# One expert pass, all table values loaded into registers at its head

## The chip, the cores and the metric

The kernel runs on one core of a Trainium2 chip. The metric is the device time of one execution in microseconds (us); the median of three runs of the kernel before is 662.95 us (661.61 to 663.0).

## The reference

The input x has 4 sequences of 1024 tokens with 128 features. A feed-forward block, a linear attention and the same feed-forward block again are added to it:

```python
x = x + 0.5 * ffn(layernorm(x))
x = x + attn(layernorm(x))
x = x + 0.5 * ffn(layernorm(x))
```

The feed-forward block has a shared expert (128 to 128 features, gelu, 128 to 128) and 31 experts of the same size, of which each token takes the 3 with the largest router probability, weighed with it:

```python
aff = softmax(x @ Wr + br)
vals, idx = top_k(aff, 3)
gates = sum(one_hot(idx, 31) * vals[..., None], axis=-2)
routed = sum over e: gates[..., e] * (gelu(x @ W1[e] + B1[e]) @ W2[e] + B2[e])
ffn(x) = gelu(x @ ws1 + bs1) @ ws2 + bs2 + routed + x
```

The attention has 16 heads of 8 features; for each token it needs running sums over the sequence of the products of k and v: out = q . cumsum(k v) / q . cumsum(k).

## The kernel before

The 4096 tokens are two groups of 16 tiles of 128 tokens, so the two feed-forward blocks are four passes q = 0 to 3, two groups each. For every pass, `route(q)` on VectorE finds each token's three experts and the slot of each (token, expert) pair in a list sorted by expert. That list is padded to 78 tiles of 128 rows, each tile of one expert. A tile's expert numbers are packed three to an integer, and the 26 integers of a group lie in `expert_tab`. The order of the work is written out by hand, one program per engine, with semaphores between them.

POOL moves rows by indirect DMA: 48 scatters for a pass (L462, 16 tiles times 3 choices, `xs_rows<-xn`) put the normalized tokens into their slots, 48 gathers (L475, `y_tok<-ys_rows`) fetch the experts' results back. POOL's program is one fixed sequence: scatter 0, scatter 1, gather 0; then the outer products of the attention (L488), with gather 1 and scatter 2 between them; scatter 3, gather 2, gather 3. The first gather of a pass waits until all results of that pass are stored, and scatter 3 waits for `slots` from `route(3)`.

A pass itself is 26 chunks of three tiles, and in it the engines work as a pipeline:
- SP's queue loads a chunk (L385, `xs_in<-xs_rows`), up to three ahead; a pass starts with all scatters of its group landed.
- TensorE transposes it (L869), VectorE copies the transposed chunk from the bank to `xsT` (L1239, `turned`).
- VectorE copies the three experts' weights from the table `experts` into a ring of four (L1233, `weights`). The expert's number is in a register, which comes from `expert_tab` by a load instruction of VectorE's sequencer (L1223).
- TensorE multiplies (L889), ScalarE applies gelu (L628, `hT`), TensorE multiplies again (L876), ScalarE copies the result out and stores it (L514, L614, `ys_rows<-ys_out`).

VectorE prepares weights and `xsT` one chunk ahead of TensorE. In pass 1, from chunk 10 on, VectorE also adds the first gathered rows to x and normalizes them for the attention, in pieces between chunks.

On every engine the chunks run in `chunk_steps`: the first and last ones are written out and the middle is a hardware loop of four chunks a turn (4, 2, 5 and 5 turns in passes 0 to 3; in pass 1 the last 16 chunks are written out). VectorE loads the table values in pieces within these steps: 2 values at chunk 0, 1 at chunk 1, then 4 every fourth chunk (in the loop by a register offset) and 3 at the end.

After pass 1, `attend(0)` projects the first tiles on TensorE (L726), ScalarE makes the features, POOL makes an outer product per tile (L488), TensorE makes running sums of it (L911) and VectorE weighs and reduces them (L1351, L1355). At its end, each gathered choice is added to x by VectorE (L1273) and the output is stored.

Of the kernel before, what the change touches and what calls it, by code (L numbers as in the profile page):

```python
# [20 lines left out]
def macaron_kernel(nc, x_in, qkv_w, qkv_b, out_w, out_b, ws1, bs1, ws2, bs2,  # L21
# [16 lines left out]
    E, _, F = we1.shape  # L38
# [13 lines left out]
    CH = 3  # L52
    CHUNKS = SLOT_TILES // CH
    RING = 4
    RP = 32
    W_COLS = 2 * F + 1
    ID_BITS = 5
# [16 lines left out]
    with ExitStack() as ctx:  # L74
# [915 lines left out]
        def _(dve):  # L990
# [224 lines left out]
            def run_experts(q):  # L1215

                g = q % GROUPS

                def expert_ids_of(c, n, i):

                    at = g * CHUNKS + c
                    at = slice(at, at + n) if isinstance(i, int) else bass.ds(i * RING + at, n)
                    _, packed = nc.values_load_multi_w_load_instructions(  # L1223
                        expert_tab[0:1, at], engines=(mybir.EngineType.DVE,), min_val=0,
                        max_val=2 ** (ID_BITS * CH) - 1,
                        skip_runtime_bounds_check_because="each of the CH numbers in a value is at most E - 1")
                    return {c + k: [((v >> (ID_BITS * u)) & (2 ** ID_BITS - 1)).with_bounds(min_val=0, max_val=E - 1)
                                    for u in range(CH)] for k, v in enumerate(packed)}

                def weights(C, i):  # L1230
                    wait_chunks(dve, y_done, C - RING + 1, i)
                    for u, e in enumerate(ids[C - q * CHUNKS]):
                        ins = dve.tensor_copy(w_ring[:, C % RING, u:u + 1, :], experts[:, bass.ds(e, 1), :])  # L1233
                    ins.then_inc(weights_copied, 1)

                def turned(C, i):
                    wait_chunks(dve, xs_transposed, C + 1, i)
                    wait_chunks(dve, h_done, C - 1, i)
                    dve.tensor_copy(xsT[:, C % 2, :], bank[C % 2][:, 0:CH * P]).then_inc(xsT_ready, 1)  # L1239

                ids = {}

                def step(C, i, head, tail):

                    c = C - q * CHUNKS
                    if c < 2 or (c - 2) % RING == 0:
                        a, b = (0, 2) if c == 0 else (2, 3) if c == 1 else (c + 1, min(c + 1 + RING, CHUNKS))
                        ids.update(expert_ids_of(a, b - a, i))
                    if head:
                        weights(C, i)  # L1250
                        turned(C, i)
                    if not tail:
                        weights(C + 1, i)
                        turned(C + 1, i)
                    k = c - (CHUNKS - 4 * RING)
                    if q == 1 and 0 <= k < 2 * TOPK:
                        if k % 2 == 0 and k:
                            dve.wait_ge(dve_step, quad_step[0])
                        quad_step[0] = mark(add_choice(0, 0, k // 2, (2 * (k % 2), 2 * (k % 2) + 1)))
                    elif q == 1 and k >= 2 * TOPK:  # L1260
                        k -= 2 * TOPK
                        for k in (TOPK,) if k == 0 else range(TOPK - 1 + 2 * k, TOPK + 1 + 2 * k):
                            if k < QUAD_STAGES:
                                quad_stage(0, 0, k)

                if q == 0:
                    dve.wait_ge(experts_loaded, 16 * N_EXPERT_W)
                chunk_steps(dve, q, step)

            def add_tiles(q, j, k, tiles):  # L1270

# [165 lines left out]
```

## Time and profile before

| what | value |
|---|---|
| median of 3 runs | 662.95 us |
| the profiled execution's own time | 662.26 us |
| its span | 660.5 us |
| TensorE busy | 471.0 us (71%) |
| VectorE busy | 469.6 us (71%) |
| ScalarE busy | 246.8 us (37%) |
| POOL busy | 460.9 us (70%) |
| pass 0, first to last matmul of a chunk, about | 107 to 155 us |
| pass 1 | 168 to 218 us |
| attention of both groups, with the routing for passes 2 and 3 | 218 to 468 us |
| pass 2 | 471 to 520 us |
| pass 3 | 532 to 581 us |

The profile is of one execution. Times in it are us from the span's start. Register instructions, waits and the table loads are work of an engine's sequencer (a q behind the engine's name, as DVEq) and don't count as busy time of the engine. A row of a timeline gives start, length, engine, line of the kernel, operation and operands, and in brackets the idle time before it with what ended it. "issue" there means that the profile shows no event that the engine waited for.

### The profile page before, as it was taken

The numbers are of one execution on the slowest core, as the hardware profiler recorded it, in microseconds if no ns is written. First come the engines' busy times: TensorE is split into PE (matmuls) and PEld (weight loads), VectorE is DVE, ScalarE is ACT, GpSimd is POOL, SyncE is SP. The second block draws the span as 40 slices with busy tenths as digits, with TensorE's granted clock in tenths as the row PEclk, the third lists the DMA queues.
The fourth block names the chain that finished last, engine by engine and source line by source line (L and its number), as shares of the span: only waits on it lengthen the run. The fifth ranks groups of instructions, "written<-read, shape, count | busy, mean of one in ns | idle before, by whom it ended". The sixth has DMA issues, their size and how long they took to land.

```text
span 660.5 us, 11436 instructions
## 1 busy us (share of the span) xinstructions
PE 471.0 (71%) x2877; PEld 374.8 (57%) x2877; DVE 469.6 (71%) x1646; ACT 246.8 (37%) x713; POOL 460.9 (70%) x441
## 2 busy tenths in 40 slices
PE   3938705993899698897757889974599479988000
PEld 3636605993898355464634456563599479976000
DVE  6893934664588499999899999978667246723951
ACT  3404202763476533142423143341266446733000
POOL 3067777777777647686777668874677777777773
PEclk9985866998799698899659898975699879999555
DMA  6999215994798300000110000012299479831331
GB/s 185 305 308 290 69 48 161 271 262 132 213 274 235 94 8 23 20 27 22 48 49 20 20 25 25 29 45 79 84 266 264 149 196 270 249 108 52 111 98 50
DMA packets 125872, 85.62 MB, mean 130 GB/s; under 512 B 10270, under 2 KB 117186, under 8 KB 125826
## 3 DMA queue, kind: packets, MB, share of 16 engines
q1 hardware_dynamic: 71938, 39.45, 20.4%
q0 software_dynamic: 12288, 25.19, 13.4%
q10 hardware_dynamic: 41600, 20.45, 11.1%
q8 instruction: 18, 0.29, 0.2%
q14 instruction: 28, 0.23, 0.1%
HBM read 39.70 MB, written 45.35 MB: 129 GB/s over the span
## 4 chain that ended last, share of the span: by engine, by line
PE 29%; POOL 26%; DVE 23%; issue 13%; DVEq 4%; ACT 2%; DMA 2%; POOLq 0%; ACTq 0%; SPq 0%
POOL y_tok L475 14%; POOL xs_rows L462 9%; PE bank L911 6%; PE bank L889 6%; PE bank L876 5%; DVE x L1273 3%; POOL w_ring L488 3%; PE bank L869 3%; DVE hot_slots L1351 3%; DVEq L1223 2%; DVE num_den L1355 2%; PE bank L726 2%; DVE xsT L1239 1%; DVE top_id L1130 1%; DVE group_stats L1017 1%
## 5 line engine op out<-in xcount | busy, mean ns | idle before, releaser
L462 POOL DMA_INDIRECT xs_rows<-xn,slots x192 | 196.5, 1023 | 97.7 <-issue 55.2
L475 POOL DMA_INDIRECT y_tok<-ys_rows,slots x192 | 189.5, 987 | 56.5 <-issue 54.6
L628 ACT ACTIVATE hT<-bank,w_ring 128x128 f32<-128x128 f32 x312 | 91.8, 365 | 129.8 <-PE bank L889 125.1
L1233 DVE COPY w_ring<-experts 128x257 f32 x312 | 83.8, 310 | 35.8 <-issue 19.2
L889 PE MATMUL bank<-xsT,w_ring 128*128 128x128 f32 x624 | 94.3, 290 | 13.4 <-DVE xsT L1239 13.3
L1239 DVE COPY xsT<-bank 128x384 f32<-128x384 f32 x104 | 57.3, 551 | 61.1 <-PE bank L869 60.8
L488 POOL TENSOR_TENSOR w_ring<-qk,v_aug 128x1152 f32<-128x1152 f32 x32 | 69.5, 2172 | 36.1 <-DVE hot_slots L1351 27.5
L889 PEld LDWEIGHTS bank<-xsT,w_ring 128*128 128x128 f32 x624 | 83.1, 203 | 18.4 <-DVE xsT L1239 18.2
L876 PE MATMUL bank<-w_ring,hT 128*128 128x128 f32 x624 | 89.1, 280 | 1.2 <-ACT hT L628 1.2
L869 PE MATMUL bank<-ident,xs_in 128*128 128x128 f32 x312 | 54.7, 289 | 46.2 <-DMA xs_in<-xs_rows 33.9
L911 PE MATMUL bank<-w_ring,tri 128*128 128x360 f32 (+1 forms) x192 | 74.9, 530 | 10.9 <-POOL w_ring L488 10.6
L876 PEld LDWEIGHTS bank<-w_ring,hT 128*128 128x128 f32 x624 | 80.2, 196 | 2.0 <-ACT hT L628 2.0
L869 PEld LDWEIGHTS bank<-ident,xs_in 128*128 128x128 f32 x312 | 40.3, 151 | 47.2 <-issue 46.4
L1273 DVE SCALAR_TENSOR_TENSOR x<-y_tok,half_gate,x 128x128 f32<-128x128 f32 x192 | 55.3, 346 | 16.3 <-DMA y_tok<-ys_rows,slots 15.4
L1351 DVE TENSOR_TENSOR hot_slots<-bank,qk 128x360 f32<-128x360 f32 (+1 forms) x96 | 50.2, 551 | 13.1 <-PE bank L911 11.2
L514 ACT ACTIVATE ys_out<-bank 128x384 f32<-128x384 f32 (+1 forms) x112 | 56.6, 505 | 7.4 <-PE bank L715 3.8
L911 PEld LDWEIGHTS bank<-w_ring,tri 128*128 128x128 f32 x192 | 36.0, 201 | 34.3 <-issue 14.2
L1355 DVE TENSOR_REDUCE num_den<-hot_slots 128x144 f32<-128x1152 f32 x32 | 43.3, 1353 | 1.1
L514 ACT ACTIVATE q_oT<-bank 128x256 f32<-128x256 f32 (+1 forms) x34 | 12.6, 371 | 73.5 <-PE bank L937 67.9
L746 PE MATMUL bank<-ident,xn 128*128 128x128 f32 x80 | 17.3, 381 | 26.2 <-DVE xn L1062 21.9
L726 PE MATMUL bank<-attn_wT,ys_out 128*128 128x384 f32 x64 | 29.2, 540 | 2.1 <-ACT ys_out L514 1.4
L746 PEld LDWEIGHTS bank<-ident,xn 128*128 128x128 f32 x80 | 13.9, 203 | 27.6 <-issue 11.7
(155 smaller groups left out, 687.7 us busy)
## 6 DMA issues: line engine op xcount, KB each, us to landing
xs_in<-xs_rows SPq DMA_DIRECT2D x104, 192.0 KB
ys_rows<-ys_out ACTq DMA_DIRECT2D x104, 192.0 KB
xs_rows<-ys_out SPq DMA_DIRECT2D x2, 4992.0 KB, 26.1
xs_rows<-xn,slots POOLq DMA_INDIRECT x192, 2.3
y_tok<-ys_rows,slots POOLq DMA_INDIRECT x192, 2.5
out_dram<-x SPq DMA_DIRECT2D x7, 256.0 KB, 2.4
x<-in_L_attn_x_dram SPq DMA_DIRECT2D x2, 512.0 KB, 4.6
out_dram<-x SPq DMA_DIRECT2D x4, 64.0 KB, 1.6
```

The lines of the kernel that those rows point to most:

```text
L462: pool.indirect_dma_start(xs_rows[g], bass.IndirectOffsetOnAxis(slots[:, n, k:k + 1], 0), xn[:, n, :], None).then_inc(xs_scattered[g], 16)
L475: pool.indirect_dma_start(y_tok[:, g * GT + t, k, :], None, ys_rows[g], bass.IndirectOffsetOnAxis(slots[:, g * GT + t, k:k + 1], 0)).then_ ...
L488: pool.tensor_tensor(kv[:, n % 2, :, :, :], k.unsqueeze(2).broadcast_to([P, HEADS, HA, HD]), v_aug[:, n % 2, :, :].unsqueeze(3).broadcast_ ...
L514: return act.activation(dst, src, ACT.Copy)
L628: ins = act.activation(hT[:, C % 2, u * P:(u + 1) * P], bank[2 + C % 2][:, u * P:(u + 1) * P], ACT.Gelu, bias=w_ring[:, C % RING, u, 2 * F ...
L869: ins = pe.transpose(bank[C % 2][:, u * P:(u + 1) * P], xs_in[:, r, u, :], ident[:])
L876: ins = pe.matmul(bank[4 + C % 2][:, u * P:(u + 1) * P], hT[:, C % 2, u * P:(u + 1) * P], w_ring[:, C % RING, u, F:2 * F], start=True, sto ...
L889: ins = pe.matmul(bank[2 + C % 2][:, u * P:(u + 1) * P], w_ring[:, C % RING, u, 0:F], xsT[:, C % 2, u * P:(u + 1) * P], start=True, stop=True)
L911: pe.matmul(bank[2 + c][:, 0:(b - a) * HA * HD], tri[:], kv[:, n % 2, a:b, :, :].rearrange("p h e d -> p (h e d)"), start=True, stop=True) ...
L1233: ins = dve.tensor_copy(w_ring[:, C % RING, u:u + 1, :], experts[:, bass.ds(e, 1), :])
L1273: ins = dve.scalar_tensor_tensor(out=x[:, t, :], in0=y_tok[:, t, k, :], scalar=half_gate[:, t, k:k + 1], in1=x[:, t, :], op0=ALU.mult, op1 ...
L1351: dve.tensor_tensor(weighed[:, a:b, :, :], s, qh[:, a:b, :].unsqueeze(2).broadcast_to([P, b - a, HA, HD]), ALU.mult).then_inc(sums_read, 1)
```

## The change

VectorE's part of a pass loads all 26 values of `expert_tab` in one call ahead of its first step, in pass 0 also ahead of the wait for the experts' weights. The loads within the steps go. `chunk_steps` is no longer used by VectorE: its 26 steps are written out, so it has no loop, and the waits of a step have constants in them in place of registers. The other engines keep their loops. What is copied, in which order, and which semaphores are waited for and raised is as before.

```diff
--- before.py
+++ after.py
@@ -1216,16 +1216,14 @@
 
                 g = q % GROUPS
 
-                def expert_ids_of(c, n, i):
-
-                    at = g * CHUNKS + c
-                    at = slice(at, at + n) if isinstance(i, int) else bass.ds(i * RING + at, n)
+                def expert_ids_of(lo, hi):
+
                     _, packed = nc.values_load_multi_w_load_instructions(
-                        expert_tab[0:1, at], engines=(mybir.EngineType.DVE,), min_val=0,
+                        expert_tab[0:1, g * CHUNKS + lo:g * CHUNKS + hi], engines=(mybir.EngineType.DVE,), min_val=0,
                         max_val=2 ** (ID_BITS * CH) - 1,
                         skip_runtime_bounds_check_because="each of the CH numbers in a value is at most E - 1")
-                    return {c + k: [((v >> (ID_BITS * u)) & (2 ** ID_BITS - 1)).with_bounds(min_val=0, max_val=E - 1)
-                                    for u in range(CH)] for k, v in enumerate(packed)}
+                    return [[((v >> (ID_BITS * u)) & (2 ** ID_BITS - 1)).with_bounds(min_val=0, max_val=E - 1)
+                             for u in range(CH)] for v in packed]
 
                 def weights(C, i):
                     wait_chunks(dve, y_done, C - RING + 1, i)
@@ -1238,14 +1236,11 @@
                     wait_chunks(dve, h_done, C - 1, i)
                     dve.tensor_copy(xsT[:, C % 2, :], bank[C % 2][:, 0:CH * P]).then_inc(xsT_ready, 1)
 
-                ids = {}
+                ids = expert_ids_of(0, CHUNKS)
 
                 def step(C, i, head, tail):
 
                     c = C - q * CHUNKS
-                    if c < 2 or (c - 2) % RING == 0:
-                        a, b = (0, 2) if c == 0 else (2, 3) if c == 1 else (c + 1, min(c + 1 + RING, CHUNKS))
-                        ids.update(expert_ids_of(a, b - a, i))
                     if head:
                         weights(C, i)
                         turned(C, i)
@@ -1265,7 +1260,8 @@
 
                 if q == 0:
                     dve.wait_ge(experts_loaded, 16 * N_EXPERT_W)
-                chunk_steps(dve, q, step)
+                for c in range(CHUNKS):
+                    step(q * CHUNKS + c, 0, c == 0, c == CHUNKS - 1)
 
             def add_tiles(q, j, k, tiles):
 
```

## Rows read from the trace of the kernel before

**Rows 1.** Chain of waits, whole span: shares of the span by line

```profile
by line: POOL y_tok L475 14.1%; issue 12.9%; POOL xs_rows L462 8.7%; PE bank L911 6.3%; PE bank L889 6.2%; PE bank L876 5.0%; DVE x L1273 3.0%; POOL w_ring L488 3.0%; PE bank L869 2.7%; DVE hot_slots L1351 2.5%; DVEq L1223 2.4%; DVE num_den
```

**Rows 2.** POOL by line, 465:528, 528:590, 590:653: count, busy us, mean ns, idle

```profile
L462 POOL DMA_INDIRECT xs_rows<-xn,slots x48 | 48.0, 1000 | 24.4 <-issue 14.3 <-DVE slots L1183 10.1
...
L475 POOL DMA_INDIRECT y_tok<-ys_rows,slots x48 | 47.8, 995 | 14.6 <-issue 14.3 <-DMA ys_rows<-ys_out 0.3
...
L475 POOL DMA_INDIRECT y_tok<-ys_rows,slots x49 | 48.5, 990 | 14.9 <-issue 14.9
```

**Rows 3.** Timeline of POOL: start us, length us, instruction [idle before <- releaser]

```profile
528.10 0.97 POOL L475 DMA_INDIRECT y_tok<-ys_rows,slots  x1 [0.30 <-issue]
...
585.53 0.94 POOL L475 DMA_INDIRECT y_tok<-ys_rows,slots  x1 [0.30 <-DMA ys_rows<-ys_out]
...
590.52 0.94 POOL L475 DMA_INDIRECT y_tok<-ys_rows,slots  x1 [0.30 <-issue]
```

**Rows 4.** Chain of waits in order of time, 516:530; start, us, what

```profile
520.52 2.20 DMA ys_rows<-ys_out
```

**Rows 5.** Groups by line, POOL, 163.5 to 225.58

```profile
L475 POOL DMA_INDIRECT y_tok<-ys_rows,slots x48 | 47.2, 984 | 14.6 <-issue 14.6
```

**Rows 6.** Timeline of POOL at the first gathers and the start of the attention

```profile
163.99 0.98 POOL L475 DMA_INDIRECT y_tok<-ys_rows,slots  x1 [0.30 <-issue]
...
224.62 0.95 POOL L475 DMA_INDIRECT y_tok<-ys_rows,slots  x1 [0.30 <-issue]
225.59 2.18 POOL L488 TENSOR_TENSOR w_ring<-qk,v_aug 128x1152 f32<-128x1152 f32 x1
```

**Rows 7.** Waits of VectorE in passes 0, 1, 3: total us, times, longest us

```profile
DVE xsT L1239 <- PE bank L869: 22.1, 12, 17.7
...
DVE xsT L1239 <- PE bank L869: 13.6, 7, 11.0
...
DVE xsT L1239 <- PE bank L869: 20.0, 13, 15.0
```

**Rows 8.** Timeline of TensorE at the start of pass 2

```profile
471.12 1.65 PE L889 MATMUL bank<-xsT,w_ring 128*128 128x128 f32 x6 [6.79 <-DVE xsT L1239]
```

**Rows 9.** Waits of TensorE for VectorE in passes 0, 1, 2, 3

```profile
PE bank L889 <- DVE xsT L1239: 1.4, 4, 0.4
...
PE bank L889 <- DVE xsT L1239: 2.0, 4, 0.9
...
PE bank L889 <- DVE xsT L1239: 8.4, 5, 6.8
...
PE bank L889 <- DVE xsT L1239: 1.5, 3, 0.6
```

**Rows 10.** Instructions of line 1223: ns min/median/max; all, at 109.5, at 468.6

```profile
L1223 DVEq TENSOR_LOAD <-expert_tab x32: 308/1145/1754, 86.9 to 573.1; - x32
...
L1223 DVEq TENSOR_LOAD <-expert_tab x1: 977/977/977, 109.5 to 109.5; - x1
...
L1223 DVEq TENSOR_LOAD <-expert_tab x1: 535/535/535, 468.6 to 468.6; - x1
```

**Rows 11.** Timeline of TensorE at the start of the attention

```profile
226.16 1.65 PE L726 MATMUL bank<-attn_wT,ys_out 128*128 128x384 f32 x2 [0.37 <-ACT q_oT L514]
...
228.16 3.57 PE L911 MATMUL bank<-w_ring,tri 128*128 128x432 f32 x6
```

**Rows 12.** Stretches: busy us PE, PEld, DVE, ACT, POOL; granted clock; DMA

```profile
228.00:229.00 1.00, 1.00 (x2) 0.50 (x2) 0.00 (x0) 0.73 (x3) 0.00 (x0) 0.50 0.00 0
...
231.00:232.00 1.00, 1.00 (x6) 0.78 (x5) 0.77 (x2) 0.00 (x0) 1.00 (x1) 1.00 0.00 0
```

**Rows 13.** Groups by line, POOL, 152.7:156.3, 190.2:199.2, 200:225.5

```profile
L462 POOL DMA_INDIRECT xs_rows<-xn,slots x2 | 2.9, 1468 | 0.6 <-issue 0.6
...
L475 POOL DMA_INDIRECT y_tok<-ys_rows,slots x7 | 7.9, 1134 | 2.1 <-issue 2.1
...
L475 POOL DMA_INDIRECT y_tok<-ys_rows,slots x21 | 20.1, 958 | 6.4 <-issue 6.4
```

## The prediction

> **What bounds the kernel now.** The first view to read is the chain of waits: it puts 2.4% of the span, some 16 us, on the table loads (DVEq L1223) [rows 1]. The chain follows one thread back, so the second question is which engine never stops beside it. That is POOL. From 465.5 its stream is 48 scatters of pass 3, 48 gathers of group 0 and 48 of group 1: the groups of both stretches have no idle time but the 0.3 us between two moves (14.3 us for 48), apart from the 10.1 us before the first scatter [rows 2]. The gathers of pass 2 start at 528.10, those of pass 3 at 590.52, and the last store of pass 2, which the first of these had to await, landed at 520.52 + 2.20 = 522.72, 5.4 us earlier [rows 3, 4]. After the last gather only adds and the output follow. So from 465.5 to the end POOL sets the time, though the chain goes through pass 2 instead.
>
> The same holds ahead of the attention. 48 gathers run from 163.99 without a gap longer than 0.3 us (14.6 us in all) and the first outer product, POOL's next instruction, begins at 225.59, at the end of the last gather (224.62 + 0.95) [rows 5, 6]. Passes 0 and 1 of the experts run beside that stream. Pass 0 waits for its tokens in front (VectorE idle 17.7 us in one piece), pass 1 for scatter 1 (11.0 us), pass 3 for scatter 3 (15.0 us) [rows 7]. Only pass 2 starts on VectorE's word: TensorE's first matmul waits 6.79 us for xsT [rows 8].
>
> The third view is who waits inside the passes. TensorE waits for VectorE 1.4, 2.0, 8.4 and 1.5 us in passes 0 to 3 [rows 9]; of the 8.4 the 6.8 is the start, so 1.6 lies between chunks. This is all that VectorE's stalls cost TensorE, far less than the durations of the loads.
>
> **The change, part by part.**
>
> *Loads removed.* Each pass had 8 loads (2, 1, five of 4 and one of 3 values), 32 in all, 308 to 1754 ns with a median of 1145 [rows 10]. Gone with them are the stalls between chunks. By rows 9 that can shorten a pass by at most 1.4, 2.0, 1.6 and 1.5 us, because next TensorE itself is the bound of a chunk.
>
> *Loads added.* 26 values at the head of each pass. No row has more than 4 values in one load. One value took 308 ns, four took 977 where the memory was quiet and up to 1754 in the middle of a pass [rows 10]. From the quiet pair one value more is (977 - 308) / 3 = 223 ns, and 26 are 308 + 25 x 223 = 5.9 us. The ends: 4 to a load at 977 (6.5 loads) is 6.4 us, 26 loads of 308 are 8.0, all at the rate of the slowest (1754 / 4 = 438) 11.4. Less than 4 us needs values cheaper than any row. I take 5.9, because the 2 values at the head of pass 2, the one place where it counts, took 535 ns, the quiet rate (308 + 223) [rows 10].
>
> The Trainium skill has two rules here. "DMA: Bandwidth & Descriptors", section "Latency and other measured facts", gives a tensor load a floor of about 600 ns and says that compilers load four at a time to spread it; by it the seven loads saved in a pass would be worth an estimated 4.2 us to VectorE; the trace's 308 ns for a single value is under that floor, and TensorE feels 1.6 us of it. "Runtime: NRT & Kernel Launch", section "Instruction fetch mechanics", says that a register costs about 200 ns even when many are loaded at once, which speaks against the change; the trace's 223 ns agrees. By the page 26 values would be an estimated 5.2 us, 0.7 under mine.
>
> *Where the long load lies.* Nothing is queued behind it but the pass's own copies (L1233, L1239); who waits for these is TensorE. Pass 0: 5.9 (or 11.4) us beside 17.7 of idling. Pass 1: VectorE stood idle 11.0 us after having loaded 2 values and copied; the extra 5.9 - 0.5 = 5.4 fits, the extra 10.9 just fits. Pass 3: 15.0, fits at either end. Pass 2: exposed, the first matmul is 5.4 us later (10.9 at the worst).
>
> *The loop written out.* The branch, the loop counter and the register waits go, as many instructions are issued per chunk otherwise; the shifts and masks are at L1233, where they are used, and stay there. Bounds: a gain is within rows 9, a loss would need issue slower than in the written-out tail that pass 1 already has. I take 0.
>
> **The sum, stage by stage.**
> Passes 0 and 1: 1.4 and 2.0 us earlier, behind POOL: 0. Start of the attention: the outer product stays at 225.59 and ends at 225.59 + 2.18 = 227.77. TensorE's next step, the running sums, began at 228.16, because the second projection was in front of it [rows 6, 11]. With pass 1 two microseconds shorter that projection is out of the way; of the 228.16 - 227.77 = 0.39 us the hand-over between the engines takes a part, and I count half as gain, 0.2 us. What is late next is POOL. Everything after it shifts by this 0.2.
> Pass 2: + 5.4 - 1.6 = + 3.8; its last store lands at 526.5 instead of 522.7. The gathers need it by 528.10 less the 0.3 of a dispatch, 527.8: covered, with 1.3 us to spare. Pass 3: start set by scatter 3, its stores 1.5 us earlier, and POOL (which saw them by 585.53 and needed them at 590.5 [rows 3]) takes no notice.
> Sum: - 0.2 us against this execution's 662.26 (span 660.5, 1.76 around it), so 662.1. This execution is 0.7 under the median of the runs, 662.95; against that I say 662.7.
>
> **The rivals.**
> *A, no change to be seen (0.62):* the sum above, 662.7. Against it: the 1.3 us of cover in pass 2 is thin.
> *B, slower, the 26 values don't go in one quiet load and pass 2 reaches the gathers (0.14):* the place is the head of pass 2, the price is the lateness beyond 5.1 us (527.8 - 522.7). It decides from 5.1 + 1.6 = 6.7 us more than now, that is a load of 7.2 us or 277 ns a value. With single loads (8.0) the end is 0.8 later, at 330 ns (8.6) 1.4, at the worst rate (11.4) 4.2: 667. For it: loads of up to 1.75 us in the middle of passes [rows 10]. Against it: the quiet 535 ns at that place.
> *C, slower, TensorE's clock (0.08):* at the start of the attention the granted clock stood at half (0.50, 1.2 GHz) and at full only from about 231 [rows 12]. If projections that come 2 us earlier leave TensorE idle before the running sums, the rise may come later; the next projection would lose half of the 1.65 us that one took at half clock, and the six running sums up to half of their 3.57 [rows 11], 0.8 to 2.6 us together. I say + 1.5: 664.2.
> *D, faster, POOL's streams end earlier (0.16):* moves are stretched where VectorE works on a few things: two scatters of 1468 ns beside the bias split and seven gathers of 1134 against 958 later [rows 13], in all 1.0 + 1.2 us. If VectorE's new timing spares them, the 2.0 us of pass 1 come through: 660.9. Against it: those instructions of VectorE are the same. The chain's 16 us at face value would be on this side too; against that stand [rows 5, 9].
>
> **How the numbers follow.** About 0.2% (1.3 us) can be told from no change. A gives no change but for 0.02 on either end, B slower 0.12, C slower 0.05, D faster 0.13, and no change in what is left of each: faster 0.15, same 0.66, slower 0.19. The range goes from D's 660.9 to a B of middling size (330 to 370 ns a value) and C, 665.0.
>
> **What would show it.** Right: loads of 5 to 7 us at four heads of passes; TensorE's waits for xsT between chunks near zero; the first matmul of pass 2 at about 476.5; POOL's gathers without a new gap; the first outer product still at the end of the gathers. Wrong: a gap of POOL before the gathers of pass 2, a load beyond 7.2 us there, an outer product before 225, or a clock that rises more than 1 us later against the running sums.

## The result, and the profile after

The changed kernel takes 659.38 us (median of 8 runs, 658.62 to 661.67) against 662.86 us of the kernel before in the same comparison (8 runs, 661.25 to 663.57): a ratio of 0.9949, 95% interval 0.9933 to 0.9965. It is faster by about 3.5 us. A second comparison gave 661.15 (12 runs) against 662.69 (35 runs), 0.9966, interval 0.9947 to 0.9984: 1.5 us. Forecast was 662.7, in a range of 660.9 to 665.0.

The profiled execution took 660.82 us, its span is 659.1. The first view after is again the chain of waits by line:

```profile
POOL y_tok L475 15%; POOL xs_rows L462 10%; PE bank L889 9%; PE bank L876 8%; PE bank L911 5%; PE bank L869 4%; DVE num_den L1351 3%; DVE hot_slots L1347 3%; DVE x L1269 3%; POOL w_ring L488 3%; DVE top_id L1130 1%; DVE group_stats L1017 1%
```

The table loads, 2.4% or 16 us of the chain before [rows 1], are gone from it, and the kernel is 3.5 us faster, not 16: the chain, which follows one thread, now has more of its length on L889 and L876 (9% and 8%; before 6.2% and 5.0%). Where the time really went is read from POOL, whose stream is cut here where its next piece of work begins. "changed again" is a second profile of the changed kernel.

| stretch of POOL's stream, us | before | after | changed again |
|---|---|---|---|
| span's start to first scatter | 35.30 | 37.35 | 37.42 |
| scatter 0 | 66.63 | 66.56 | 66.61 |
| scatter 1 | 62.05 | 61.89 | 62.05 |
| gather 0, beside pass 1 | 61.60 | 60.60 | 60.55 |
| first to 17th outer product | 118.50 | 117.68 | 117.71 |
| 17th outer product to scatter 3 | 121.38 | 121.20 | 121.25 |
| scatter 3, beside pass 2 | 62.64 | 62.26 | 62.53 |
| gather 2, beside pass 3 | 62.41 | 61.73 | 61.57 |
| gather 3 | 61.86 | 61.66 | 61.78 |
| last gather to the end | 8.14 | 8.15 | 8.15 |

Two lines carry most of it in both profiles: 1.0 us in the gathers beside pass 1 and 0.8 us in the first half of the attention; 0.7 to 0.8 us lies in gather 2. Against them stands the first line, 2.05 us longer. TensorE worked the first route longer at half clock in these executions. The same two multiplications in the timeline of TensorE, before and then after:

```profile
27.12 1.10 PE L807 MATMUL bank<-xnT,ws_sb 128*128 128x512 f32 x2 [0.69 <-ACT sharedT L604]
```

```profile
27.17 2.05 PE L807 MATMUL bank<-xnT,ws_sb 128*128 128x512 f32 x2 [0.54 <-ACT sharedT L604]
```

No instruction of the change has run by then (the first load is at 88.9). Of the 14 profiles of this study 5 start late (37.1 to 37.4): three of the six with the whole change, two of the eight others. It is one reason why executions of one kernel lie some microseconds apart. Without it the profiled execution would be 3.5 us shorter than the one before, as much as lies between the first comparison's medians.

**The gathers of pass 0.** POOL by line, the 48 gathers, to be held against [rows 5]:

```profile
L475 POOL DMA_INDIRECT y_tok<-ys_rows,slots x48 | 46.2, 963 | 14.6 <-issue 14.6
```

As many moves, as many dispatches (14.6 us in both), but 46.2 us of work in place of 47.2. The timeline of POOL in the middle of pass 1 shows which, first before, then after (start, length):

```profile
190.53 1.17 POOL L475 DMA_INDIRECT y_tok<-ys_rows,slots  x1 [0.30 <-issue]
192.01 1.30 POOL L475 DMA_INDIRECT y_tok<-ys_rows,slots  x1 [0.30 <-issue]
193.61 1.29 POOL L475 DMA_INDIRECT y_tok<-ys_rows,slots  x1 [0.30 <-issue]
195.21 1.09 POOL L475 DMA_INDIRECT y_tok<-ys_rows,slots  x1 [0.30 <-issue]
...
197.85 1.20 POOL L475 DMA_INDIRECT y_tok<-ys_rows,slots  x1 [0.30 <-issue]
```

```profile
191.05 0.94 POOL L475 DMA_INDIRECT y_tok<-ys_rows,slots  x1 [0.30 <-issue]
192.30 1.02 POOL L475 DMA_INDIRECT y_tok<-ys_rows,slots  x1 [0.30 <-issue]
193.63 1.29 POOL L475 DMA_INDIRECT y_tok<-ys_rows,slots  x1 [0.30 <-issue]
195.22 0.94 POOL L475 DMA_INDIRECT y_tok<-ys_rows,slots  x1 [0.30 <-issue]
196.47 0.94 POOL L475 DMA_INDIRECT y_tok<-ys_rows,slots  x1 [0.31 <-issue]
197.72 0.94 POOL L475 DMA_INDIRECT y_tok<-ys_rows,slots  x1 [0.31 <-issue]
```

Beside them VectorE adds gathered rows to x in pairs; its timeline before, then one pair after:

```profile
191.28 0.59 DVE L1273 SCALAR_TENSOR_TENSOR x<-y_tok,half_gate,x 128x128 f32<-128x128 f32 x2
192.88 0.59 DVE L1273 SCALAR_TENSOR_TENSOR x<-y_tok,half_gate,x 128x128 f32<-128x128 f32 x2
194.47 0.59 DVE L1273 SCALAR_TENSOR_TENSOR x<-y_tok,half_gate,x 128x128 f32<-128x128 f32 x2
```

```profile
191.24 0.60 DVE L1269 SCALAR_TENSOR_TENSOR x<-y_tok,half_gate,x 128x128 f32<-128x128 f32 x2
```

A pair comes every 1.60 us, and a stretched gather with its dispatch lasts 1.30 + 0.30 = 1.60 us. Before, the pairs began 0.75, 0.87, 0.86 and 0.90 us behind the start of four gathers in a row, near their ends, and these four are stretched; the fifth, at 197.85, has a pair at its start and copies of weights at its end. After, the pairs start at 189.49, 191.24, 192.90, 194.50, 196.16 and 197.91, and only the one at 194.50 begins so near a gather's end (0.87 us) and stretches it, to 1.29 us. A pair that falls elsewhere costs little or nothing: the one at 191.24 lies wholly inside the gather at 191.05, which takes 0.94 us.

**Pass 1.** The window of pass 1, before and then after (length, busy time and count of TensorE, its weight loads, VectorE, ScalarE, POOL; then granted clock, DMA share, GB/s):

```profile
167.50:217.60 50.10, 47.67 (x390) 46.00 (x390) 39.72 (x145) 32.53 (x103) 38.23 (x39) 0.95 0.85 238
```

```profile
169.40:216.00 46.60, 46.24 (x390) 45.63 (x390) 40.27 (x145) 32.60 (x103) 35.42 (x37) 0.94 0.91 254
```

TensorE's waits for xsT, 2.0 us before [rows 9], are gone, and its 390 matmuls take 1.4 us less busy time as well. The pass is 3.4 us shorter, not 2.0. At its end TensorE transposes the first q and k of the attention; what releases this releases POOL's first outer product too. Its row after (before: 225.34):

```profile
223.97 0.45 PE L935 MATMUL bank<-ident,qk 128*128 128x128 f32 x1 [1.04 <-ACT qk L547]
```

Counted from the end of scatter 1, this transposition stood at +61.66 before and the gathers were done at +61.88: two streams that end together. After, it is +58.47 and +60.88.

**The attention.** Windows of before, where the granted clock fell to half (1.2 GHz) twice within the first half of the attention, and windows at the same distances from the first outer product after:

```profile
251.40:254.80 3.40, 3.40 (x9) 1.94 (x8) 3.15 (x16) 0.00 (x0) 2.16 (x3) 0.50 0.13 39
...
275.30:278.70 3.40, 3.40 (x9) 2.18 (x8) 3.18 (x15) 0.00 (x0) 2.20 (x3) 0.50 0.14 39
```

```profile
252.20:255.60 3.40, 3.40 (x15) 1.94 (x14) 3.26 (x17) 0.38 (x1) 2.16 (x3) 1.00 0.16 39
...
276.10:279.50 3.40, 3.16 (x15) 1.81 (x13) 3.29 (x10) 0.59 (x3) 2.50 (x2) 1.00 0.16 39
```

TensorE has 9 matmuls in such a window at half clock and 15 at full. From the first outer product, the fourth began at +14.27 before and +14.37 after, the eighth at +38.33 and +37.76, the twelfth at +61.84 and +60.66: 0.6 to 0.7 us goes at each of these two places. The other profiles bear it out. From the fourth to the twelfth product it is 46.3 us in the eight of the 14 profiles without either fall, 46.8 and 47.1 in the two with one, and 47.5 to 47.6 in the four with both. TensorE's busy time does not tell the two kernels apart: it was busy for 17.2 of the 20.4 us from the rise of the clock to the first fall before, and for 16.4 of the 19.5 us up to the same place after.

**The loads.** The loads of the four passes, each by itself (minimum, median and maximum are one):

```profile
L1221 DVEq TENSOR_LOAD <-expert_tab x1: 2316/2316/2316, 88.9 to 88.9; - x1
...
L1221 DVEq TENSOR_LOAD <-expert_tab x1: 6997/6997/6997, 154.6 to 154.6; - x1
...
L1221 DVEq TENSOR_LOAD <-expert_tab x1: 2140/2140/2140, 468.5 to 468.5; - x1
...
L1221 DVEq TENSOR_LOAD <-expert_tab x1: 8154/8154/8154, 514.9 to 514.9; - x1
```

### The profile page after: what moved, and what is told of

The parts are those of the page before. It is cut to its first block, busy times and chain, and to the rows that moved or that the text cites. A ratio compares the mean times of both kernels' runs of the same rounds, so it can differ in the third digit from the quotient of the medians.

```text
span 659.1 us, 11258 instructions
## 1 busy us (share of the span) xinstructions
PE 465.9 (71%) x2877; PEld 372.8 (57%) x2877; DVE 466.5 (71%) x1645; ACT 246.9 (37%) x713; POOL 459.0 (70%) x441
## 4 chain that ended last, share of the span: by engine, by line
PE 32%; POOL 27%; DVE 24%; issue 10%; DMA 3%; ACT 2%; DVEq 0%; POOLq 0%; ACTq 0%; SPq 0%
POOL y_tok L475 15%; POOL xs_rows L462 10%; PE bank L889 9%; PE bank L876 8%; PE bank L911 5%; PE bank L869 4%; DVE num_den L1351 3%; DVE hot_slots L1347 3%; DVE x L1269 3%; POOL w_ring L488 3%; DVE top_id L1130 1%; DVE group_stats L1017 1%; DMA ys_rows<-ys_out 1%; DMA xs_in<-xs_rows 1%; DVE quad_stats L1017 1%
## 5 line engine op out<-in xcount | busy, mean ns | idle before, releaser
L889 PE MATMUL bank<-xsT,w_ring 128*128 128x128 f32 x624 | 92.8, 288 | 7.4 <-DVE xsT L1237 7.3
L1231 DVE COPY w_ring<-experts 128x257 f32 x312 | 80.5, 306 | 20.4 <-issue 20.0
L869 PE MATMUL bank<-ident,xs_in 128*128 128x128 f32 x312 | 55.3, 292 | 49.3 <-DMA xs_in<-xs_rows 34.4
L876 PE MATMUL bank<-w_ring,hT 128*128 128x128 f32 x624 | 88.4, 278 | 1.2 <-ACT hT L628 1.2
L889 PEld LDWEIGHTS bank<-xsT,w_ring 128*128 128x128 f32 x624 | 83.5, 204 | 8.6 <-DVE xsT L1237 8.6
L911 PE MATMUL bank<-w_ring,tri 128*128 128x360 f32 (+1 forms) x192 | 73.2, 520 | 15.0 <-POOL w_ring L488 14.8
L876 PEld LDWEIGHTS bank<-w_ring,hT 128*128 128x128 f32 x624 | 79.6, 195 | 2.0 <-ACT hT L628 2.0
L1347 DVE TENSOR_TENSOR hot_slots<-bank,qk 128x360 f32<-128x360 f32 (+1 forms) x96 | 49.4, 550 | 16.4 <-PE bank L911 15.5
```

What stands on the lines that cost most here:

```text
L869: ins = pe.transpose(bank[C % 2][:, u * P:(u + 1) * P], xs_in[:, r, u, :], ident[:])
L876: ins = pe.matmul(bank[4 + C % 2][:, u * P:(u + 1) * P], hT[:, C % 2, u * P:(u + 1) * P], w_ring[:, C % RING, u, F:2 * F], start=True, sto ...
L889: ins = pe.matmul(bank[2 + C % 2][:, u * P:(u + 1) * P], w_ring[:, C % RING, u, 0:F], xsT[:, C % 2, u * P:(u + 1) * P], start=True, stop=True)
L911: pe.matmul(bank[2 + c][:, 0:(b - a) * HA * HD], tri[:], kv[:, n % 2, a:b, :, :].rearrange("p h e d -> p (h e d)"), start=True, stop=True) ...
L1347: dve.tensor_tensor(weighed[:, a:b, :, :], s, qh[:, a:b, :].unsqueeze(2).broadcast_to([P, b - a, HA, HD]), ALU.mult).then_inc(sums_read, 1)
```

## The experiments

Three theories at first: the loop that was written out; the stalls of the loads in pass 1; the other passes. After the first four kernels the question was by which way pass 1 brings its gain.

**The steps written out, loads in their old pieces.**

```diff
-                chunk_steps(dve, q, step)
+                for c in range(CHUNKS):
+                    step(q * CHUNKS + c, 0, c == 0, c == CHUNKS - 1)
```

> VectorE's 26 steps are written out, the table loads stay in pieces where they were (2, 1, 4, 4, 4, 4, 4, 3 values). Theory 1 (the gain of the whole change, 3.5 us, comes through POOL's stream: its moves are stretched less by VectorE's work in pass 1 and at the end, and the attention follows): the loads still stall VectorE by 1 to 2 us every fourth chunk, so its adds of pass 1 stay packed as before; POOL's gathers of pass 0 take 61.6 us as before, total between 0 and -1 us. Theory 2 (the loop itself, its branch and register waits, is what costs): -3 us or more. Theory 3 (the loads on the chain of waits): within 0.5 us of the kernel before.

Measured: 663.13 us (12 runs), 1.0007 of before, interval 0.9986 to 1.0027. The loop itself gives nothing that can be told. Its profile has pass 1 shorter by 0.9 us (transposition at +60.75) and gathers as long as before (+61.85).

**The change in pass 1 alone, and in all passes but pass 1.**

```diff
+            def run_experts(q):
+                (run_experts_after if q in (1,) else run_experts_before)(q)
```

The second has `(0, 2, 3)` for `(1,)`.

> The whole change in pass 1 alone. Theory 1: the gathers of pass 0 beside pass 1 take 60.6 instead of 61.6 us and the first half of the attention 117.7 instead of 118.5, so about -1.8 us (-0.8 to -2.8). If each pass gave its share of removed stalls, -0.9 us. If the gain lies at the end of the kernel (passes 2 and 3), 0.

> The whole change in passes 0, 2 and 3 alone. Theory 1: scatter 3 and the gathers beside and behind passes 2 and 3 become shorter by 0.4 + 0.7 + 0.2 us and scatter 1 beside pass 0 by 0.2, so about -1.5 us (-0.5 to -2.5). If each pass gave its share, -2.6 us. If all of the gain is in pass 1 and the attention behind it, 0.

Measured: pass 1 alone 661.5 us, 0.9967 (0.995 to 0.9983); all the others 662.43, 0.999 (0.9972 to 1.0008). Some two thirds of the gain or more sit in pass 1 (0.33% of 0.34 to 0.51%); what the others give can't be told from nothing, nor from the 1.5 us of theory 1. The way is not shown by this profile, which is of the longest execution of its 12 (664.85 us): its gathers took 61.1 us and the first half of the attention 119.3, where theory 1 expected 60.6 and 117.7.

**Loads of other sizes, at the head of pass 0 of the changed kernel.**

```diff
+                if q == 0:
+                    for i, n in enumerate((1, 2, 3, 4, 5, 6, 8, 12, 13, 16, 20)):
+                        dve.tensor_copy(scrap[:, i:i + 1], zero_row[:, bass.ds(expert_ids_of(0, n)[n - 1][0], 1)])
```

> The changed kernel, and at the head of pass 0, where VectorE idles some 16 us, loads of 1, 2, 3, 4, 5, 6, 8, 12, 13, 16 and 20 values, each with a copy of one column behind it. If a load costs 308 ns and 223 ns for each further value, as in the forecast, 20 values take 4.5 us; if there is a cheaper way above some size, as 2.1 to 2.3 us for 26 values in the quiet heads of passes 0 and 2 suggest, the row of sizes shows a step or another slope. Total within 0.5 us of the changed kernel, since the head of pass 0 waits for POOL's scatters anyway; later by 5 us or more if it doesn't.

Measured: 659.87 us, 0.9954 (0.9935 to 0.9973): the extra loads put the load of 26 some 12 us later and cost nothing that can be told, so the head of pass 0 is as hidden as forecast. Loads of 2 and 3 values (533 and 746 ns, in one row), of 4, of 26 in pass 0 and of 26 in pass 1:

```profile
L1222 DVEq TENSOR_LOAD <-expert_tab x2: 533/640/746, 87.8 to 88.5; - x2
...
L1222 DVEq TENSOR_LOAD <-expert_tab x1: 394/394/394, 89.5 to 89.5; - x1
...
L1222 DVEq TENSOR_LOAD <-expert_tab x1: 2140/2140/2140, 98.8 to 98.8; - x1
...
L1222 DVEq TENSOR_LOAD <-expert_tab x1: 7094/7094/7094, 152.8 to 152.8; - x1
```

Four values are cheaper than three. The four begin at the first value of the table; counted from there, a multiple of four values is a multiple of 16 bytes. The kernel before loaded its fours from the values 3, 7, 11 and so on, and the group of passes 1 and 3 begins at value 26, which is no multiple of four either. That made the next three.

**Pieces aligned: the kernel before, rows 32 apart, beginning at value 1, so that each four begins at a multiple of four.**

```diff
+    TAB, TAB_AT = 32, 1
-                    at = g * CHUNKS + c
+                    at = g * TAB + TAB_AT + c
```

> The kernel before, loop and pieces kept, but the two rows of the table of experts are 32 values apart and begin at value 1, so that every piece of four begins at a multiple of four. Theory 1 (the loads of four cost 1 to 1.75 us only because they begin off a multiple of four, and what the change gives is their stalls): a load of four takes 0.4 to 0.6 us, TensorE's waits for xsT between chunks are mostly gone, the gathers of pass 0 beside pass 1 end about 1 us earlier, and the time falls by 2 to 3.5 us, as in the changed kernel, to about 660. Theory 2 (what counts is that the loads are out of the steps altogether, or that pass 1's steps have another cadence): loads as short, but under 1 us of gain. Theory 3 (a load costs by the number of values wherever it begins): loads of four stay at 1 to 1.75 us and the time at 663.

Measured: 661.84 us, 0.9987 (0.997 to 1.0003). The loads from 109 us on in pass 0, here and then in the kernel before:

```profile
L1224 DVEq TENSOR_LOAD <-expert_tab x5: 342/352/416, 109.6 to 137.0; - x5
```

```profile
L1223 DVEq TENSOR_LOAD <-expert_tab x4: 977/1626/1647, 109.5 to 132.1; - x4
```

The loads of four fell to a quarter, TensorE's waits for xsT in pass 1 to 0.6 us, and the transposition came at +58.96. The gathers stayed at +61.84, three of them at 1223, 1294 and 1312 ns. So the first half of theory 1 holds and its second half doesn't: stalls that go don't by themselves spare the gathers. The time is between the two theories, and its interval reaches no change.

**The changed kernel with both rows aligned.**

```diff
+    TAB, TAB_AT = 32, 0
-                        expert_tab[0:1, g * CHUNKS + lo:g * CHUNKS + hi], engines=(mybir.EngineType.DVE,), min_val=0,
+                        expert_tab[0:1, g * TAB + TAB_AT + lo:g * TAB + TAB_AT + hi], engines=(mybir.EngineType.DVE,), min_val=0,
```

> The changed kernel with the two rows of the table 32 values apart instead of 26, so that both begin at a multiple of four. Theory 1 (loads that begin off a multiple of four go value by value): the loads of passes 1 and 3 take 2.1 to 2.5 us instead of 7.0 and 8.2, like those of passes 0 and 2; since both were hidden, in 11.0 and 15.0 us of idling, the time stays at 659.4, within 0.5. Theory 2 (the loads in passes 1 and 3 are slow because DMAs and POOL are busy then): they stay at 7 to 8 us. If the time falls by 1 us or more, pass 1's load was not hidden.

Measured: 660.46 us, 0.996 (0.9942 to 0.9979). The loads of passes 1 and 3:

```profile
L1222 DVEq TENSOR_LOAD <-expert_tab x1: 3556/3556/3556, 151.6 to 151.6; - x1
...
L1222 DVEq TENSOR_LOAD <-expert_tab x1: 2997/2997/2997, 512.1 to 512.1; - x1
```

They are half and a third as long as in the changed kernel, most of the way to 2.1 us, and the time doesn't fall: pass 1's and pass 3's loads were hidden. And here the gathers of pass 0 are as long as in the kernel before (four of 1292 to 1312 ns, done at +62.09). Which gathers are hit is a matter of rhythm, and a shift of the load at the head goes with another one. The kernel is still 0.4% faster than the one before, so the shorter gathers are not needed for a gain of that size; in its profile the attention is 1.0 us shorter, as in the changed kernel. Three of the four long gathers have a pair of adds at their end. The fourth has three copies of weights there and no add:

```profile
197.39 1.31 POOL L476 DMA_INDIRECT y_tok<-ys_rows,slots  x1 [0.31 <-issue]
...
197.91 0.68 DVE L1232 COPY w_ring<-experts 128x257 f32 x3
```

**Six loads of 26 at the head of pass 2 of the changed kernel.**

```diff
+                for i in range(5 if q == 2 else 0):
+                    dve.tensor_copy(scrap[:, i:i + 1], zero_row[:, bass.ds(expert_ids_of(0, CHUNKS)[i][0], 1)])
```

> The changed kernel with five more loads of 26 values at the head of pass 2, each followed by a copy of one column so that it can't be dropped. Each should take about what that head's load took in the changed kernel (2.14 us), so the first matmul of pass 2 comes about 10.7 us later, at about 483. In the changed kernel the last store of pass 2 landed at 520.9 and POOL's first gather of pass 2, which began at 527.5, could take it as late as about 527.2: 6.3 us to spare. Theory 1 (the prediction's cover holds: pass 2 lies behind scatter 3 until it is later than that): POOL gets a gap of about 4.4 us ahead of the gathers of pass 2 and the time is about 4.4 us above the changed kernel's, some 664. Theory 2 (pass 2 itself sets the time, as the chain of waits reads): all 10.7 us come through, some 670. Theory 3 (the cover is larger than worked out, the gathers wait for something else): no gap, 659 to 660.

Measured: 667.31 us, 1.0059 (1.0038 to 1.008), 6 to 8 us over the changed kernel's two medians. POOL's timeline:

```profile
524.12 0.96 POOL L463 DMA_INDIRECT xs_rows<-xn,slots  x1 [0.30 <-issue]
533.78 1.09 POOL L476 DMA_INDIRECT y_tok<-ys_rows,slots  x1 [8.71 <-DMA ys_rows<-ys_out]
```

Theory 1's gap is there, twice as wide as expected. Two rows of the timeline of all engines tell why:

```profile
526.41 5.10 SPq L386 DMA_DIRECT2D xs_in<-xs_rows  x6
...
528.25 0.38 ACTq L615 DMA_DIRECT2D ys_rows<-ys_out  x1
```

The last store was issued 9.0 us later than in the changed kernel (519.28), as the 9.8 us of later first matmul lead one to expect, but it landed only some 5 us after its issue, not 1.65. By then SP's queue loads six chunks of pass 3. That these loads hold the store up is read from the rows, not tried. The place is covered as the prediction says, and once the cover is used up it costs more than the lateness left over: the cover was put at 6.3 us, so 9.8 us of lateness leave 3.5, and the gap is 8.7.

**The adds of pass 1 replaced by sums over a bank, in the kernel before** (the twelve adds are left out of the computation). The first form sums 256 columns, the second 160.

```diff
-                        quad_step[0] = mark(add_choice(0, 0, k // 2, (2 * (k % 2), 2 * (k % 2) + 1)))
+                        if k == 0:
+                            dve.wait_ge(y_gathered[0], 16 * 4 * TOPK)
+                        for v in range(2):
+                            ins = dve.tensor_reduce(scrap[:, 2 * k + v:2 * k + v + 1], bank[7][:, 0:256], AXX, ALU.add)
+                        quad_step[0] = mark(ins)
```

> The kernel before with the twelve adds of gathered rows to x in the middle of pass 1 left out, and in the place of each a sum over 256 columns of a PSUM bank into one column (about as long, one input, and no row of x or of the gathered rows read). Steps, loads and stalls are the kernel before's. Theory 1 (POOL's moves beside pass 1 are stretched where an add of VectorE with two inputs from SBUF falls on them): the five gathers of 1087 to 1300 ns between 190 and 198 become about 950 ns, the 48 gathers of pass 0 take about 60.4 us instead of 61.6, and the time falls by at least 1 us, to about 662 or below. Theory 2 (they are stretched by the memory traffic of the pass, or by DMA): the stretched gathers stay, and the time stays at 663.

> As adds_as_bank_sums (kernel before, twelve adds of pass 1 left out), but each add is replaced by a sum over 160 columns, so that a pair takes about as long as the pair of adds (0.59 us) and not longer (0.74). Counted from the end of the last scatter of pass 1, the kernel before had its gathers done at +61.88 and the transposition that the first outer product waits for at +61.66. Theory 1 (two covers, both must go: gathers and pass 1 end together before the attention): gathers done at about +60.9, transposition still at about +61.7, first outer product at about +61.7, time 663.0, no change that can be measured. Theory 2 (the gathers alone set the attention's start): first outer product at +60.9, time about 662.

Measured: 662.99 us, 0.9999 (0.9981 to 1.0016), and 662.63, 0.9998 (0.9979 to 1.0017). In the first form the gathers beside the sums, POOL by line over 188.0 to 199.5, and then POOL's start of the attention in the timeline:

```profile
L476 POOL DMA_INDIRECT y_tok<-ys_rows,slots x10 | 9.4, 944 | 3.0 <-issue 3.0
```

```profile
226.60 2.17 POOL L489 TENSOR_TENSOR w_ring<-qk,v_aug 128x1152 f32<-128x1152 f32 x1 [1.80 <-ACT qk L548]
```

Ten gathers of 944 ns, none stretched, where the kernel before had five of 1087 to 1300 ns. Three of the sums run across a gather's end (they begin 0.73, 0.92 and 0.71 us behind the start of the gathers at 190.96, 192.20 and 195.95), and these gathers take 940 to 944 ns. So it is the adds, or the order of work that they set, that stretched those five. They are not alone in it: in this same profile a gather of pass 0 at 183.10 takes 1216 ns with copies of weights at its end, and one of written_out at 197.50 takes 1297 ns with statistics of x at its end. The Trainium skill, "SBUF — State Buffer", section "SBUF: two separate sides", says that VectorE and GpSimd share one pair of ports. By it, whichever starts first, an operation of VectorE with two inputs from SBUF or one of GpSimd that reads SBUF, holds the pair for its whole length while the other is kept out. The trace agrees in part: one add takes 333 ns, and a gather whose end it meets takes up to 0.36 us longer. But the gather at 191.05 after began ahead of its two adds, which ran inside it at their usual length, and neither side was held up; here the measurement decides.

And the second row shows why nothing was won: the sums are longer than the adds (408 to 333 ns), so pass 1 became longer (transposition at +62.81), and POOL, done at +60.94, waited 1.80 us for it. In the kernel before the two ends were 0.2 us apart, so whichever of them alone is shortened, the other holds. The short sums (308 ns) had the gathers done at +60.85 and pass 1 in time (+60.39), and the attention began 1.0 us earlier. The first outer product is where theory 2 put it (+60.86), and theory 1's late transposition (+61.7) is missed. The time settles nothing: its interval reaches from 1.4 us below the kernel before to 1.1 above, so it holds theory 2's 662 and no change. In that execution, the shortest of its 12 (660.69 us), the attention was 1.0 us longer (240.90 against 239.88 from the first outer product to scatter 3).

**Short loads and short sums together; the sums in the changed kernel; the changed kernel again.** The edits are those above.

> pieces_aligned (loop kept, short loads of four) and in it the sums of sums_short in the place of the twelve adds, which are left out. pieces_aligned had the gathers done at +61.84 and the transposition at +58.96. Theory 1 (both must go): gathers done at about +60.9, first outer product there, and the time 1 us below pieces_aligned's 661.84, about 660.8, though the sums alone gave nothing. Theory 2 (the gathers' length is not what sets the start): first outer product at +61.8, time 661.8.

> The changed kernel with the twelve adds of pass 1 replaced by sums over 160 columns of a bank (adds left out). In the changed kernel only one of the gathers beside the adds was still stretched (1293 ns). Theory 1 (the change had already taken nearly all the stretch): gathers done at +60.5 to +60.9, time within 0.5 us of the changed kernel's. Theory 2 (the adds still cost POOL about 1 us): gathers done at +59.9, time 1 us lower.

> The changed kernel once more, beside the others of this call, with another profile. Expected: 659.4 to 659.9; start of POOL's first scatter at about 35.3 if the late clock rise of the first profile (31.3 in place of 26.1, first scatter at 37.4) belonged to that execution alone, again 37.4 if it belongs to the change; gathers of pass 0 done at +60.9; from the first to the 17th outer product 117.7 us (kernel before 118.5) without half-clock stretches at about +26 and +50 us after the first, if what the attention gains belongs to the change; 118.3 or more with such stretches if it was the luck of that execution.

Measured: 661.36 us, 0.9981 (0.9957 to 1.0006); 659.83, 0.9954 (0.9937 to 0.9972); 661.15, 0.9966 (0.9947 to 0.9984). The sums add nothing that can be told to the changed kernel's gain, and the gathers are done at +60.81 with them and +60.83 without, so the change had taken nearly all of the stretch that the adds make. aligned_sums is not told apart from pieces_aligned: its gathers were done at +61.43 and not at the +60.9 of theory 1, and one, with copies of weights at its end, was still stretched to 1217 ns. The changed kernel's second time is 1.3 us above the upper end of what was expected (659.4 to 659.9). The changed kernel repeated its gathers (+60.83) and its attention (117.71), but the late start too, so that one was not the luck of a single execution; whether the change favours it, three profiles of six against two of eight don't settle.

All 14 profiles side by side, in us. "q, k" is the transposition, "done" the end of the gathers, both counted from the end of scatter 1; "attention" runs from the first outer product to scatter 3; the last two columns are when, counted from the first outer product, the clock was granted in full and when it fell to half again.

| kernel | 48 gathers | q, k | done | attention | full | half |
|---|---|---|---|---|---|---|
| before | 47.25 | 61.66 | 61.88 | 239.88 | +5.4 | +25.8 |
| written_out | 47.23 | 60.75 | 61.85 | 239.02 | +5.8 | +26.3 |
| all_but_pass1 | 47.32 | 61.89 | 61.94 | 241.00 | +4.7 | +25.2 |
| pieces_aligned | 47.21 | 58.96 | 61.84 | 240.50 | +7.5 | +75.8 |
| adds_as_bank_sums | 46.31 | 62.81 | 60.94 | 239.89 | +7.5 | +75.8 |
| sums_short | 46.22 | 60.39 | 60.85 | 240.90 | +4.5 | +25.0 |
| aligned_sums | 46.80 | 59.27 | 61.43 | 238.42 | +5.6 | +26.1 |
| pass1_only | 46.77 | 58.25 | 61.40 | 241.37 | +8.4 | +49.3 |
| after | 46.24 | 58.47 | 60.88 | 238.88 | +6.3 | +95.0 |
| changed_again | 46.20 | 58.34 | 60.83 | 238.96 | +6.1 | +94.9 |
| load_sizes | 46.36 | 58.62 | 61.00 | 239.09 | +6.3 | +95.1 |
| pass2_six_loads | 46.17 | 58.41 | 60.80 | 238.94 | +6.3 | +95.0 |
| changed_sums | 46.18 | 58.40 | 60.81 | 238.98 | +6.2 | +94.9 |
| changed_aligned | 47.47 | 57.96 | 62.09 | 238.88 | +6.5 | +74.8 |

The six kernels with the whole change (the last six) have one attention, 238.9 to 239.1 us, whatever else was done to them, and no fall of the clock before +74.8; six of the other eight have one or two by then. These eight range from 238.4 to 241.4, with a mean of 240.1. This puts the change at about 1.2 us in the attention beside the 1.0 in the gathers, 2.2 us together, between the 1.5 and the 3.5 us of the two comparisons. It is an average over single executions, and the attention differs from one to the next: written_out, whose median shows no gain, has 239.02 in an execution of 660.20 us, the shortest of its 12, and changed_aligned has the attention's share without the gathers'. The ends of the range of times point the same way: over all comparisons 109 runs of the kernel before lie between 659.86 and 666.06 us, the 20 of the changed kernel between 658.62 and 662.48. The best ones are 1.2 us apart, the worst 3.6.

## Why the prediction was wrong

The step that failed is "Passes 0 and 1: 1.4 and 2.0 us earlier, behind POOL: 0". It took the length of POOL's stream as given, so that nothing of pass 1 could come through. In its place the gathers beside pass 1 took 1.0 us less and the attention began 1.0 us earlier. The sentence that everything after it shifts by 0.2 us failed with it: the first half of the attention became 0.8 us shorter, and gather 2 by 0.7.

- *POOL's moves.* Rival D named what happened: moves stretched beside VectorE's work. I gave it 0.16 because "those instructions of VectorE are the same". They are, and it doesn't matter: what counts is when they fall. The table loads between chunks are part of VectorE's rhythm, the rhythm decides which gathers have an add at their end, and without these loads the gathers were 0.9 to 1.1 us shorter in four of the five profiles of the whole change that keep the adds, and as long as before in the fifth, changed_aligned. Of D's two terms, 1.0 and 1.2 us [rows 13], the second came nearly whole; of the two scatters beside the bias split one still took 1.47 us, the other 1.12, and scatter 1 as a whole lost 0.2 us.
- *Pass 1's gain.* "At most 2.0" was mis-sized: 3.4 us. The waits of [rows 9] are only the time in which TensorE stood still in the trace. Its busy time for the same 390 matmuls fell by another 1.4 us. Some of that gain was needed, because pass 1 and the gathers ended 0.2 us apart; for the 1.0 us that came through, the forecast 2.0 would have done.
- *The start of the attention.* 0.2 us forecast, 1.0 measured, for the two reasons above.
- *The clock.* Rival C had the right place and the wrong sign. The full clock did come later against the first outer product, 6.3 us instead of 5.4, and the fourth product was 0.1 us later for it. But the two half-clock stretches at +25.8 and +49.7 were gone, worth about 1.2 us together. I had read the rows of the start [rows 12] and not the rest of the attention.
- *The loads.* 5.9 us each was wrong at all four places: 2.3, 7.0, 2.1 and 8.2. That less than 4 us would need values cheaper than any row was right, and such values came: 82 ns each. It was drawn from rows whose beginnings differ, and what a load costs hangs on where it begins. At the place where it counts, the head of pass 2, it was 3.8 us too long: TensorE's wait there was 7.3 us instead of 6.8, the last store was issued 1.2 us earlier than before (519.28, [rows 4] has 520.52), and POOL's gathers followed without a gap. At the two places where it was long it stayed hidden, as forecast. The rule of "Runtime: NRT & Kernel Launch" in the Trainium skill, section "Instruction fetch mechanics", 200 ns for a register also in bulk, which I found confirmed by 223 ns, speaks of uncached reads, and for this table in SBUF it fits neither case: 26 values took 82 ns each from an aligned beginning (2140 ns) and 269 and 314 ns from value 26.
- *What held.* The loop at nothing (1.0007), passes 0 and 3 hidden, the cover of pass 2, POOL as the engine that sets the time, the first outer product at the end of the gathers, no wait of TensorE for xsT between chunks.
- *The range.* Its lower end was one rival's price, counted once. Gathers, attention and gather 2 moved the same way (1.0, 0.8 and 0.7 us in the profile), and their sum lies below it.

**What stays open.** Why the attention keeps one length with the whole change and not with pass 1's change alone (241.37 in one profile, of an execution that at 664.85 us was the longest of its 12 runs). There the clock was granted in full only 8.4 us behind the first product, the fourth product began at +15.37 instead of +14.37, and the clock fell once, at +49.3; why it did so is not shown. Why some copies and adds at a gather's end stretch it and others don't. And what shortens gather 2 by 0.7 us: the kernel before had 61.6 to 62.8 us there in other forms too, so a part may be the execution's.

## What to carry to other kernels

Where two streams end within a fraction of a microsecond, as +61.66 and +61.88 here, a change to one alone is worth hardly more than that fraction, and a change that shortens both is worth what the lesser of the two gives. The length of an indirect move is no constant where VectorE adds two SBUF operands beside it: count the moves that are stretched, look where in a move the other engine's work falls, and take the whole stretch as possible gain and as possible loss. Align what a sequencer loads into registers to four values, which costs nothing and made these loads two to four times shorter, though neither of the two aligned kernels gained time by it that could be told.

## What the runs showed of the hardware

- A load of 4 values that began at a multiple of 16 bytes, counted from the table's start, took 342 to 416 ns in pass 0 of pieces_aligned, elsewhere there up to 605 and once 940; in the kernel before, off such a multiple, 976 to 1754 [rows 10]. Loads of 1, 2 and 3 took 308 [rows 10], 533 and 746: more for three than for four. Sizes from the aligned beginning: 5 values 622 ns, 6 810, 8 689, 12 860, 13 1156, 16 1233, 20 1350, 26 2140. The Trainium skill, "Advanced Engine Details and Errata", section "SBUF Cachelines", gives SBUF lines of 16 bytes and full speed for accesses that stay on one. The trace agrees for fours; the three values, on one line as well, took 746 ns. That lines are the cause is not shown: the steps from 1 to 2 to 3 values (225 and 213 ns) and from 4 to 5 (228) also fit a load that takes full fours in one go and what is left over value by value.
- An indirect move of 944 ns was lengthened by up to 0.36 us when an add with two SBUF inputs fell on its end (1300 ns in the kernel before), as much beside copies of weights (1312 ns in changed_aligned) and statistics of x (1297 ns in written_out), and not each time. With a sum out of a PSUM bank at its end it took 940 to 1033 ns.
- TensorE's granted clock can fall from 2.4 to 1.2 GHz for 3.4 us in the middle of the attention, which cost 0.5 to 0.8 us each time. Whether it does went with how the stretch begins: full at +4.5 to +5.8 us was followed by a fall at about +25 or +26 in all five such profiles, full at +6.1 us or later in none of the other nine.
